# A transformer tower on one core: load queues and order of the first mix, and who splits the weights

## The chip, the core and the metric

The kernel runs on one core of one Trainium2 chip. The metric is device time in microseconds (us), the median of several runs. Every matmul runs on TensorE (PE); VectorE (DVE), ScalarE (ACT) and GpSimd (POOL) do the elementwise work, and SyncE (SP) issues the loads and stores.

## The reference, cut to what matters

```python
h = einsum('bhid,oi,od->bho', x, weighted_sum, weight)        # x: (4, 512, 256, 4), h: (4, 512, 256)
h = h + attention_block(layernorm(h))                          # rmsnorm, qkv, kernel attention exp(-t*t/2), proj,
                                                               # rmsnorm, conv1 (256->512), gelu, conv2, residuals
h = h + real(ifft(fft(layernorm(h)) @ w_freq)) + bias          # one 256x256 matrix once DFT and inverse are folded in
```

All data is float32. The first line is the "mix": for each of four batches b and each of four slices d, a 256x256 weight `weighted_sum * weight[:, d]` is multiplied with x[b, d], and the four are summed.

## The kernel before, in words

Precision is kept by splitting each operand of a product. ScalarE copies the float32 value to a rounded float32r ("hi"), VectorE or GpSimd subtracts it from the original ("lo"), and PE adds three products: hi x hi, lo x hi, hi x lo (`split_mm`, L250 to L254). Every product therefore needs a split of its weights and of its data beforehand, and in three queues.

The tokens are worked in four quarters b of 512. For each b the mix runs over d = 0 to 3; x[b, d] sits in a ring of four slots `x_ring[:, d]` (two halves i of 512 columns, the input channels) with `xhi_ring` and `xlo_ring` beside it. The mixed output has two halves o, one PSUM bank each (`TOK_BANK + o`), which ScalarE copies to `h` (`h_out`, L686). A round b on PE (L256) starts with both banks copied out. Between its parts PE does small jobs of the quarter before: `mean1` (L520, needs `hsum1`, L1075), `ss1` (the square sums, L276), and `bc1` (L288, broadcasts of two norms). Their chain is: `hsum1` (VectorE), mean (PE), `center1` (VectorE), `square1` (ScalarE, L695), `square_sum` (GpSimd, L992), `ss1` (PE), `stats1` (VectorE, L1090), `rn1_pow` (GpSimd, L966), `bc1` (PE), `rmsnorm1` and `layernorm1` (VectorE). After round 3 PE does the DFT products and then the attention and the convolutions.

The order of work on each engine is the order of the calls, written out by hand; each step waits on semaphores, and what stands behind a waiting step on its engine waits too. Queues in the stretch that is changed:

- SP (L219 to L240): `ws`, the first row of `w`, x[0,0], the other rows of `w`, x[0,1] to x[0,3], the vectors, x[1,0] to x[1,3] (each when the ring slot's lo split is done), the QKV weights once the last `wtok_lo` is ready, the DFT and frequency tables, the projection, x[2, :], then conv1, x[3, :], conv2.
- PE: 13 warm-up matmuls on constants (the trace counts each twice, as two passes), then `first_tok_mix(0..3)` (L500), which for each d waits for both splits of the weights before anything, and for lo of x.
- ScalarE: for each d the hi split of the weights `wtok_hi` (L670), then of the two halves of x (L680); x[1,0] to x[1,2]; then for each b `h_out`, x[b+1,3], `xn_split(b-1)`, `square1`, x[b+2, 0 to 2] (with the QKV hi split in round 0, conv1 in round 2, conv2 in round 3).
- VectorE: for each d the product that makes the weight chunk `wtok` (L1053), and the lo split of x (L1071); the lo split of the first weight chunk; later per b `hsum1`, `rmsnorm1(b-1)`, `layernorm1(b-1)`, `center1`, lo splits, `stats1`.
- GpSimd: the lo splits of weight chunks 1 to 3 (L939); scaling of the QKV and conv1 weights by a gain per row (L956); `square_sum` and `rn1_pow` per b; the lo split of the QKV, conv1 and conv2 weights (L964); the bias added to `u` (L979).

The weights pass through the buffer `stage`, the space of `wtok`: the next load waits for the lo split of the one before.

Of the kernel before, what the change touches and what calls it, by code (L numbers as in the profile page):

```python
# [31 lines left out]
F32 = mybir.dt.float32  # L32
# [35 lines left out]
WARM_UP = 13  # L68
# [4 lines left out]
def build(nc, x, ws, w, vec, qkv_w, proj_w, conv1_w, conv2_w, dft, freq, out):  # L73
    with ExitStack() as ctx:
# [90 lines left out]
        first_hi_ready, first_lo_ready = sem("first_hi_ready"), sem("first_lo_ready")  # L165
        x_in = [sem(f"x_in{s}") for s in range(D)]
        w_rest_in = sem("w_rest_in")
# [11 lines left out]
        wscaled, whi_ready, wlo_ready = sem("wscaled"), sem("whi_ready"), sem("wlo_ready")  # L179
# [33 lines left out]
        def _(sp):  # L213
            def load_x(b, d):
                if b >= 1:
                    sp.wait_ge(xlo_ready, D * (b - 1) + d + 1)
# [9 lines left out]
            for d in range(D):  # L226
                load_x(1, d)
            sp.wait_ge(wtok_lo_ready, D)
            sp.dma_start(stage[:, 0:CH * 3 * C], qkv_w).then_inc(qkv_in, 16)
            sp.dma_start(dft_sb.rearrange("p a c n -> p (a c n)"), dft).then_inc(dft_in, 16)  # L230
            sp.dma_start(freq_sb.rearrange("p a c n -> p (a c n)"), freq).then_inc(dft_in, 16)
            sp.dma_start(proj[:].rearrange("p c n -> p (c n)"), proj_w).then_inc(proj_in, 16)
            for d in range(D):
                load_x(2, d)
# [14 lines left out]
        def _(pe):  # L249
# [6 lines left out]
            def tok_mix(b, d, halves=range(CH)):  # L256

                pe.wait_ge(xlo_ready, D * b + d + 1)
# [241 lines left out]
            def first_tok_mix(d):  # L500

                pe.wait_ge(wtok_lo_ready, d + 1)
                order = [(i, o) for i in range(CH) for o in range(CH)]
                if d == D - 1:
                    pe.wait_ge(xlo_ready, d + 1)
                    order = [(i, o) for o in range(CH) for i in range(CH)]
                else:
                    pe.wait_ge(first_lo_ready, d + 1)
                for i, o in order:
                    if (i, o) == (1, 0):  # L510
                        pe.wait_ge(xlo_ready, d + 1)
                    wc = slice(i * C + o * P, i * C + o * P + P)
                    mm = split_mm(ps[:, TOK_BANK + o, :], wtok_hi[:, d, wc], wtok_lo[:, d, wc],
                                  xhi_ring[:, d, i * T:(i + 1) * T], xlo_ring[:, d, i * T:(i + 1) * T],
                                  d == 0 and i == 0, d == D - 1 and i == CH - 1)
                    if d == D - 1 and (i, o) == (CH - 1, 0):
                        mm.then_inc(tok_half0, 1)
                mm.then_inc(tok_chunk, 1)
# [147 lines left out]
        def _(act):  # L666
            def copy(dst, src, done):
                nc.scalar.activation(dst, src, ACT.Copy).then_inc(done, 1)  # L668

            def wtok_split(d):  # L670
                act.wait_ge(wtok_ready, d + 1)
                copy(wtok_hi[:, d, :], wtok[:, d, :], wtok_hi_ready)
# [7 lines left out]
            def first_x_split(d):  # L680

                act.wait_ge(x_in[d], 16)
                copy(xhi_ring[:, d, 0:T], x_ring[:, d, 0:T], first_hi_ready)
                copy(xhi_ring[:, d, T:2 * T], x_ring[:, d, T:2 * T], xhi_ready)
# [19 lines left out]
            def weight_split(n, dst, src):  # L704
                if n == CONV2:
                    act.wait_ge(c2_in, 16)
                else:
                    act.wait_ge(wscaled, n + 1)
                copy(dst, src, whi_ready)
# [105 lines left out]
            for d in range(D):  # L815
                wtok_split(d)
                first_x_split(d)
            for d in range(3):
                x_split(1, d)
            for b in range(B):  # L820
                h_out(b)
# [8 lines left out]
                square1(b)  # L830
                if b == 3:
                    weight_split(CONV2, c2_hi[:].rearrange("p c n -> p (c n)"), stage[:, 0:HT * C])
                if b + 2 < B:
                    x_split(b + 2, 0)
                if b + 2 < B:
                    x_split(b + 2, 1)
                if b == 0:
                    weight_split(QKV, qkv_hi[:].rearrange("p c n -> p (c n)"), stage[:, 0:CH * 3 * C])
                if b == 2:
                    weight_split(CONV1, c1_hi[:].rearrange("p c n -> p (c n)"), stage[:, 0:CH * HID])  # L840
                if b + 2 < B:
                    x_split(b + 2, 2)
# [9 lines left out]
            q_square(0, 1)  # L852
            q_exp(0)
# [63 lines left out]
        def _(pool):  # L917
# [19 lines left out]
            def wtok_lo_split(d):  # L937
                pool.wait_ge(wtok_hi_ready, d + 1)
                nc.gpsimd.tensor_tensor(wtok_lo[:, d, :], wtok[:, d, :], wtok_hi[:, d, :].bitcast(F32),  # L939
                                        ALU.subtract).then_inc(wtok_lo_ready, 1)  # L940

# [9 lines left out]
            def scale_weights(n, width, loaded):  # L951

# [513 lines left out]
```

## Time and profile before

| what | value |
|---|---|
| time before, median of 3 runs | 221.61 us (219.05 to 223.01) |
| span of the profiled execution | 220.5 us (no time of its own is given beside it) |
| median of the runs less that span | 1.1 us |
| PE busy | 207.0 us, 94% |
| DVE busy | 145.3 us, 66% |
| ACT busy | 108.3 us, 49% |
| POOL busy | 68.9 us, 31% |
| load sizes | x slice 512 KB, QKV 768, conv 512, frequency table 512, `ws` 256, DFT 256, projection 256, `w` 128 + 384 |

In the span the first 70 us are the four mixes, the rest is attention, convolutions and the last matrix. "Idle before" in a row is the time in which the engine stood still ahead of the instruction, with the one that released it.

### The profile page before, as it was taken

How to read it: one execution, taken by the hardware profiler on the slowest of the kernel's cores; microseconds unless marked ns; L12 is line 12 of the kernel's file. 1: busy time of each engine (PE TensorE's matmuls, PEld its weight loads, DVE VectorE, ACT ScalarE, POOL GpSimd, SP SyncE). 2: the span in 40 equal slices, each digit the busy share in tenths (PEclk: the TensorE clock that was granted, in tenths of full speed). 3: DMA queues.
4: the chain of work that ended last, by engine and by line, in shares of the span. 5: the costliest groups of instructions: out<-in, count | busy, mean ns of one | idle time of the engine just before them, and what ended most of it. 6: DMA issues, size and time to landing. Idle time of an engine off the chain costs nothing.

```text
span 220.5 us, 2832 instructions
## 1 busy us (share of the span) xinstructions
PE 207.0 (94%) x1058; PEld 170.3 (77%) x1058; DVE 145.3 (66%) x205; ACT 108.3 (49%) x149; POOL 68.9 (31%) x65
## 2 busy tenths in 40 slices
PE   8699998869989999899999999999999999999991
PEld 8487776558768887788988989897888788787780
DVE  1698428993833958845455347848757896974584
ACT  3566347254422606656148047598562748531531
POOL 3153339159068237700002103012021021042630
PEclk9799999997999999999999999999999999999999
DMA  5948960570002100000000000000000000200025
GB/s 161 394 160 259 401 244 3 194 282 3 0 0 55 42 3 1 0 3 0 0 0 0 3 0 1 3 0 0 1 0 3 0 0 1 95 3 0 0 95 190
DMA packets 4909, 14.34 MB, mean 65 GB/s; under 512 B 672, under 2 KB 800, under 8 KB 4896
## 3 DMA queue, kind: packets, MB, share of 16 engines
q1 hardware_dynamic: 4896, 14.17, 17.9%
q8 instruction: 8, 0.13, 0.2%
q14 instruction: 5, 0.04, 0.1%
HBM read 12.07 MB, written 2.10 MB: 64 GB/s over the span
## 4 chain that ended last, share of the span: by engine, by line
PE 54%; DVE 3%; issue 1%; ACT 1%; POOL 1%
PE ps L252 11%; PE ps L254 11%; PE ps L253 11%; PE ps L407 3%; PE ps L276 3%; PE ps L381 2%; PE ps L357 2%; PE ps L359 2%; PE ps L361 2%; PE ps L284 2%; PE ps L551 2%; PE ps L421 2%; PE ps L431 2%; DVE m_lo L1146 1%; POOL rn L990 1%
## 5 line engine op out<-in xcount | busy, mean ns | idle before, releaser
L668 ACT ACTIVATE xhi_ring<-x_ring 128x512 fp32r<-128x512 f32 (+1 forms) x36 | 27.2, 770 | 11.8 <-DMA x_ring<-x 8.1
L252 PE MATMUL ps<-xhi_ring,wtok_hi 128*128 128x512 f32 x64 | 27.9, 436 | 2.4 <-DVE xlo_ring L1071 2.1
L253 PE MATMUL ps<-xhi_ring,wtok_lo 128*128 128x512 f32 x64 | 26.4, 412 | 0.0
L254 PE MATMUL ps<-xlo_ring,wtok_hi 128*128 128x512 f32 x64 | 26.3, 411 | 0.0
L995 POOL TENSOR_TENSOR sq<-sq 128x512 f32<-128x512 f32 x8 | 12.2, 1524 | 40.1 <-ACT sq L783 24.2
L1064 DVE TENSOR_TENSOR xlo_ring<-x_ring,xhi_ring 128x1024 fp32r<-128x1024 f32 x12 | 15.7, 1311 | 7.1 <-ACT xhi_ring L668 7.1
L995 POOL TENSOR_TENSOR x_ring<-x_ring 128x512 f32<-128x512 f32 x4 | 5.1, 1286 | 45.0 <-ACT x_ring L760 45.0
L252 PEld LDWEIGHTS ps<-xhi_ring,wtok_hi 128*128 128x128 f32 x64 | 12.9, 201 | 6.3 <-issue 3.6
L990 POOL TENSOR_TENSOR rn<-st,minus_half 128x4 f32<-128x4 f32 x8 | 8.5, 1067 | 28.8 <-DVE st L1216 21.2
L770 ACT ACTIVATE x_ring<-ps,vecs 128x512 f32<-128x512 f32 x16 | 10.8, 676 | 9.5 <-PE ps L254 9.4
L253 PEld LDWEIGHTS ps<-xhi_ring,wtok_lo 128*128 128x128 f32 x64 | 12.7, 198 | 3.2 <-issue 0.7
L717 ACT ACTIVATE k<-ps 128x256 f32<-128x256 f32 x16 | 5.8, 383 | 19.1 <-PE ps L361 13.0
L254 PEld LDWEIGHTS ps<-xlo_ring,wtok_hi 128*128 128x128 f32 x64 | 12.8, 200 | 2.9
L1153 DVE COPY v<-ps 128x256 f32<-128x256 f32 x16 | 6.6, 421 | 12.1 <-ACT k L717 12.1
L252 PE MATMUL ps<-xn_hi,c_hi 128*128 128x512 f32 x32 | 13.6, 424 | 0.0
L1238 DVE TENSOR_TENSOR xlo_ring<-x_ring,xhi_ring 128x512 fp32r<-128x512 f32 x16 | 11.0, 688 | 3.9 <-ACT xhi_ring L668 3.8
L252 PE MATMUL ps<-xhi_ring,c_hi 128*128 128x512 f32 x32 | 13.2, 413 | 0.0
L972 POOL TENSOR_TENSOR rn<-st,minus_half 128x4 f32<-128x4 f32 x8 | 9.8, 1242 | 10.2 <-DVE st L1094 10.2
L357 PE MATMUL ps<-qkv_hi,xn_hi 128*128 128x512 f32 x32 | 12.9, 404 | 0.0
L254 PE MATMUL ps<-xlo_ring,c_hi 128*128 128x512 f32 x32 | 12.6, 395 | 0.0
L253 PE MATMUL ps<-xhi_ring,c_lo 128*128 128x512 f32 x32 | 12.6, 394 | 0.0
L254 PE MATMUL ps<-xn_lo,c_hi 128*128 128x512 f32 x32 | 12.6, 393 | 0.0
(138 smaller groups left out, 521.6 us busy)
## 6 DMA issues: line engine op xcount, KB each, us to landing
x_ring<-x SPq DMA_DIRECT2D x16, 512.0 KB, 6.0
out<-h SPq DMA_DIRECT2D x8, 256.0 KB, 2.4
wtok<-conv_w SPq DMA_DIRECT2D x2, 512.0 KB, 3.8
wtok<-qkv_w SPq DMA_DIRECT2D x1, 768.0 KB, 7.2
k<-freq SPq DMA_DIRECT2D x1, 512.0 KB, 9.5
v<-w SPq DMA_DIRECT2D x1, 384.0 KB, 6.0
hsum<-ws SPq DMA_DIRECT2D x1, 256.0 KB, 2.7
k<-dft SPq DMA_DIRECT2D x1, 256.0 KB, 6.1
```

What stands on the lines that cost most here:

```text
L252: nc.tensor.matmul(bank_ap, w_hi, m_hi_, start=first, stop=False)
L253: nc.tensor.matmul(bank_ap, w_lo, m_hi_, start=False, stop=False)
L254: return nc.tensor.matmul(bank_ap, w_hi, m_lo_, start=False, stop=last)
L276: mm = nc.tensor.matmul(ps[:, STAT_BANK, col + t:col + t + 1], squares[:, 0, t * P:(t + 1) * P], ones[:, 0:1], start=True, stop=True)
L357: nc.tensor.matmul(ps[:, bank, :], xn_hi[:, b, c, rows], qkv_hi[:, c, C:3 * C], start=(c == 0), stop=False)
L668: nc.scalar.activation(dst, src, ACT.Copy).then_inc(done, 1)
L770: nc.scalar.activation(g[:, j, :], ps[:, CONV1_BANK + (HT * b + j) % 2, :], ACT.Gelu, bias=vecs[:, V_CONV1B + j:V_CONV1B + j + 1]).then_in ...
L972: nc.gpsimd.tensor_tensor(rn1[:, cols], st1[:, cols], minus_half[:, cols], ALU.pow).then_inc(rn1_ready, 1)
L990: nc.gpsimd.tensor_tensor(rn[:], st[:], minus_half[:, 0:TT], ALU.pow).then_inc(done, 1)
L995: nc.gpsimd.tensor_tensor(squares[:, 0, :], squares[:, 0, :], squares[:, 1, :], ALU.add).then_inc(done, 1)
L1064: nc.vector.tensor_tensor(xlo_ring[:, d, :], x_ring[:, d, :], xhi_ring[:, d, :].bitcast(F32), ALU.subtract).then_inc(xlo_ready, 1)
L1238: nc.vector.tensor_tensor(glo[:, b % 2, j, :], g[:, j, :], ghi[:, b % 2, j, :].bitcast(F32), ALU.subtract).then_inc(gelo_ready, 1)
```

## The change: first loads and mix, weight splits

SP's queue now begins with x[0,0] in two halves, then the rest of `w`, x[0,1] to x[0,3], the vectors, x[1, :] and x[2, :]. ScalarE issues `ws` in two halves, the first row of `w`, and later, after its split of the first mix, the QKV weights (ahead of the split of x[1,0]) and the tables and projection (behind it). PE warms up with 10 matmuls; its first mix goes through units of one half i of one slice d: hi x hi for both output halves, then hi x lo, then lo x hi, with a wait ahead of each pair. All lo splits of weights are VectorE's. The scaling of QKV and conv1 is folded into the hi split (ScalarE, scale operand) and into the lo split (VectorE, one operation per half of the rows). The bias on `u` goes to ScalarE. In the rounds, `center1` comes ahead of `layernorm1`, the split of x[b+2,0] ahead of `square1`, and that of x[b+1,2] at the head of the next round.

```diff
-WARM_UP = 13
+WARM_UP = 10
@@ sync
-            sp.dma_start(ws_sb[:], ws).then_inc(ws_in, 16)
-            sp.dma_start(w_bc[:, 0:1, :].rearrange("p d o -> p (d o)"), w[:, 0:C]).then_inc(w_in, 16)
-            load_x(0, 0)
+            for i in range(CH):
+                sp.dma_start(x_ring[:, 0, i * T:(i + 1) * T], x[0, 0, :, i * T:(i + 1) * T]).then_inc(
+                    first_x_in if i == 0 else x_in[0], 16)
             sp.dma_start(w_bc[:, 1:D, :].rearrange("p d o -> p (d o)"), w[:, C:D * C]).then_inc(w_rest_in, 16)
...
+            for b in (1, 2):
+                for d in range(D):
+                    load_x(b, d)
             sp.wait_ge(wlo_ready, QKV + 1)
             sp.dma_start(stage[:, 0:CH * HID], conv1_w).then_inc(c1_in, 16)
@@ tensor, first_tok_mix(d), for each half i
+                    pe.wait_ge(first_xhi_ready, unit)
+                    for o in range(CH):
+                        nc.tensor.matmul(ps[:, TOK_BANK + o, :], wtok_hi[:, d, wc[o]], xhi,
+                                         start=(d == 0 and i == 0), stop=False)
+                    pe.wait_ge(first_xlo_ready, unit)
+                    for o in range(CH):
+                        nc.tensor.matmul(ps[:, TOK_BANK + o, :], wtok_hi[:, d, wc[o]], xlo, start=False, stop=False)
...
@@ scalar
+            def weight_hi(n, dst, src, width, loaded):
+                act.wait_ge(loaded, 16)
+                act.wait_ge(gains_ready, 3)
+                for c in range(CH):
+                    nc.scalar.activation(dst[:, c, :], src[:, c * width:(c + 1) * width], ACT.Copy,
+                                         scale=gain[:, 2 * n + c:2 * n + c + 1]).then_inc(whi_ready, 1)
+            def u_bias(b):
+                act.wait_ge(u_ready, b + 1)
+                for c in range(CH):
+                    a = u[:, c, b * T:(b + 1) * T]
+                    nc.scalar.activation(a, a, ACT.Identity, bias=gbias[:, c:c + 1]).then_inc(ub_ready, 1)
...
+            act.dma_start(ws_sb[:, 0:C], ws[:, 0:C]).then_inc(ws_in, 16)
+            act.dma_start(w_bc[:, 0:1, :].rearrange("p d o -> p (d o)"), w[:, 0:C]).then_inc(w_in, 16)
+            act.dma_start(ws_sb[:, C:CH * C], ws[:, C:CH * C]).then_inc(ws_rest_in, 16)
+            first_x_split(0, 0)
+            first_wtok_split(0)
+            first_x_split(0, 1)
+            first_wtok_split(1)
+            for d in range(1, D):
+                wtok_split(d)
+                first_x_split(d, 0)
+                first_x_split(d, 1)
+            act.wait_ge(wtok_lo_ready, D - 1)
+            act.dma_start(stage[:, 0:CH * 3 * C], qkv_w).then_inc(qkv_in, 16)
+            x_split(1, 0)
+            act.dma_start(dft_sb.rearrange("p a c n -> p (a c n)"), dft).then_inc(dft_in, 16)
+            act.dma_start(freq_sb.rearrange("p a c n -> p (a c n)"), freq).then_inc(dft_in, 16)
+            act.dma_start(proj[:].rearrange("p c n -> p (c n)"), proj_w).then_inc(proj_in, 16)
+            x_split(1, 1)
             for b in range(B):
+                if b + 1 < B:
+                    x_split(b + 1, 2)
                 h_out(b)
...
                 if b + 2 < B:
                     x_split(b + 2, 0)
+                square1(b)
...
+                if b >= 1:
+                    u_bias(b - 1)
+            c2_split()
@@ gpsimd: wtok_lo_split, scale_weights, weight_lo, u_bias taken out
@@ vector
+            def weight_lo(n, dst, hi, src, width):
+                for c in range(CH):
+                    dve.wait_ge(whi_ready, CH * n + c + 1)
+                    last = nc.vector.scalar_tensor_tensor(
+                        out=dst[:, c, :], in0=src[:, c * width:(c + 1) * width],
+                        scalar=gain[:, 2 * n + c:2 * n + c + 1], in1=hi[:, c, :].bitcast(F32),
+                        op0=ALU.mult, op1=ALU.subtract)
+                last.then_inc(wlo_ready, 1)
...
+            first_wtok_build(0)
+            first_x_lo_split(0, 0)
+            first_wtok_build(1)
+            first_wtok_lo_split(0)
+            first_x_lo_split(0, 1)
+            first_wtok_lo_split(1)
+            wtok_build(1)
+            first_x_lo_split(1, 0)
+            wtok_lo_split(1)
+            wtok_build(2)
+            first_x_lo_split(1, 1)
+            first_x_lo_split(2, 0)
+            wtok_lo_split(2)
+            wtok_build(3)
+            first_x_lo_split(2, 1)
+            first_x_lo_split(3, 0)
+            wtok_lo_split(3)
+            first_x_lo_split(3, 1)
+            x_lo_split(1, 0)
+            x_lo_split(1, 1)
...
             v_copy(0, 1)
+            c2_lo_split()
             m_join()
```

## Rows read from the trace of the kernel before

**Rows 1.** The page's engine table: busy us, share of the span, instructions.

```profile
PE 207.0 (94%) x1058; PEld 170.3 (77%) x1058; DVE 145.3 (66%) x205; ACT 108.3 (49%) x149; POOL 68.9 (31%) x65
```

**Rows 2.** Timeline of PE: start us, us, instruction, [idle before]; landmarks of the rounds.

```profile
8.12 0.58 PE L252 MATMUL ps<-xhi_ring,wtok_hi 128*128 128x512 f32 x1 [2.08 <-DVE xlo_ring L1071]
...
20.25 0.39 PE L253 MATMUL ps<-xhi_ring,wtok_lo 128*128 128x512 f32 x1
20.47 0.39 PE L254 MATMUL ps<-xlo_ring,wtok_hi 128*128 128x512 f32 x1
21.16 0.47 PE L252 MATMUL ps<-xhi_ring,wtok_hi 128*128 128x512 f32 x1 [0.29 <-ACT h L668]
...
36.37 0.48 PE L252 MATMUL ps<-xhi_ring,wtok_hi 128*128 128x512 f32 x1
...
54.86 0.48 PE L252 MATMUL ps<-xhi_ring,wtok_hi 128*128 128x512 f32 x1
...
69.48 1.95 PE L320 MATMUL ps<-k 128*128 128x128 f32 x16
```

**Rows 3.** Timeline of PE: the gaps of rounds 2 and 3, the slow matmuls.

```profile
40.29 1.12 PE L525 MATMUL ps<-hsum,mean_w 128*128 128x512 f32 x2 [0.93 <-DVE hsum L1078]
...
47.35 1.02 PE L276 MATMUL ps<-ones,sq 128*128 128x1 f32 x8 [1.81 <-POOL sq L995]
...
50.51 0.63 PE L253 MATMUL ps<-xhi_ring,wtok_lo 128*128 128x512 f32 x1
50.94 0.63 PE L254 MATMUL ps<-xlo_ring,wtok_hi 128*128 128x512 f32 x1
...
63.52 1.02 PE L276 MATMUL ps<-ones,sq 128*128 128x1 f32 x8 [0.69 <-POOL sq L995]
```

**Rows 4.** Windows: from:to, us, busy by engine, granted PE clock, DMA share, GB/s.

```profile
6.00:8.10 2.10, 0.04 (x1) 0.01 (x1) 0.82 (x2) 1.15 (x2) 0.00 (x0) 1.00 1.03 371
8.10:12.00 3.90, 3.88 (x10) 3.07 (x11) 3.35 (x7) 2.73 (x6) 1.74 (x2) 0.56 0.95 379
```

**Rows 5.** Timelines of POOL and DVE: sum of squares, split, sum of h.

```profile
28.16 1.28 POOL L995 TENSOR_TENSOR sq<-sq 128x512 f32<-128x512 f32 x1
...
35.88 3.80 POOL L964 TENSOR_TENSOR qkv_lo<-wtok,qkv_hi 128x1536 fp32r<-128x1536 f32 x1
...
36.25 3.98 DVE L1078 TENSOR_TENSOR hsum<-h 128x512 f32<-128x512 f32 x1
...
54.90 0.90 DVE L1078 TENSOR_TENSOR hsum<-h 128x512 f32<-128x512 f32 x1 [2.20 <-ACT h L668]
```

**Rows 6.** The page's DMA issues: count, KB each, median us to landing.

```profile
x_ring<-x SPq DMA_DIRECT2D x16, 512.0 KB, 6.0
...
v<-w SPq DMA_DIRECT2D x1, 384.0 KB, 6.0
```

**Rows 7.** Timeline of DVE: lo splits of x in the first mix.

```profile
7.28 1.29 DVE L1071 TENSOR_TENSOR xlo_ring<-x_ring,xhi_ring 128x512 fp32r<-128x512 f32 x2 [1.28 <-ACT xhi_ring L668]
...
10.46 3.07 DVE L1071 TENSOR_TENSOR xlo_ring<-x_ring,xhi_ring 128x512 fp32r<-128x512 f32 x2 [0.55 <-ACT xhi_ring L668]
```

**Rows 8.** Timeline of ACT: table load, h of quarter 0, x[2,0].

```profile
0.78 1.28 ACT L668 ACT_TABLE_LOAD   x1 [0.78 <-PEq L1460]
...
20.43 1.07 ACT L668 ACTIVATE h<-ps 128x512 f32<-128x512 f32 x2
...
30.45 1.06 ACT L668 ACTIVATE xhi_ring<-x_ring 128x1024 fp32r<-128x1024 f32 x1 [3.11 <-DMA x_ring<-x]
```

**Rows 9.** Timeline of SP's queue: the third and fourth of four issues in a row.

```profile
19.05 0.43 SPq L231 DMA_DIRECT2D k<-freq  x1
19.53 1.56 SPq L232 DMA_DIRECT2D proj<-proj_w  x1
```

**Rows 10.** PE's waits: who for whom, us in total, times, longest.

```profile
PE ps L390 <- DVE ksum_masked L1167: 0.6, 1, 0.6
```

**Rows 11.** Timeline of ACT: the squares of k in the second attention batch.

```profile
91.04 0.64 ACT L717 ACTIVATE k<-ps 128x256 f32<-128x256 f32 x2
```

More of the change, by code:

```diff
@@ L500, in first_tok_mix @@
             def first_tok_mix(d):
[L502 to L517, printed above, removed]
+                for i in range(CH):
+                    unit = CH * d + i + 1
+                    xhi, xlo = (r[:, d, i * T:(i + 1) * T] for r in (xhi_ring, xlo_ring))
+                    wc = [slice(i * C + o * P, i * C + o * P + P) for o in range(CH)]
+                    if d == 0:
+                        pe.wait_ge(first_whi_ready, i + 1)
+                    else:
+                        pe.wait_ge(wtok_hi_ready, d)
+                    pe.wait_ge(first_xhi_ready, unit)
[5 more added lines that the diff above has]
+                        nc.tensor.matmul(ps[:, TOK_BANK + o, :], wtok_hi[:, d, wc[o]], xlo, start=False, stop=False)
+                    if d == 0:
+                        pe.wait_ge(first_wlo_ready, i + 1)
+                    else:
+                        pe.wait_ge(wtok_lo_ready, d)
+                    for o in range(CH):
+                        mm = nc.tensor.matmul(ps[:, TOK_BANK + o, :], wtok_lo[:, d, wc[o]], xhi, start=False,
+                                              stop=(d == D - 1 and i == CH - 1))
+                        if d == D - 1 and i == CH - 1 and o == 0:
+                            mm.then_inc(tok_half0, 1)
@@ L678, in x_split, with first_x_split @@
                 copy(xhi_ring[:, d, :], x_ring[:, d, :], xhi_ready)
[L680 to L684, printed above, removed]
+            def first_x_split(d, i):
+                if d == 0 and i == 0:
+                    act.wait_ge(first_x_in, 16)
+                else:
+                    act.wait_ge(x_in[d], 16)
+                copy(xhi_ring[:, d, i * T:(i + 1) * T], x_ring[:, d, i * T:(i + 1) * T], first_xhi_ready)
             def h_out(b):
@@ L852, in _ @@
             q_square(0, 1)
+            u_bias(3)
             q_exp(0)
@@ L1009, in _ @@
             constants()
-            for d in range(1, D):
-                wtok_lo_split(d)
             gains()
-            pool.wait_ge(gains_ready, 3)
-            scale_weights(QKV, 3 * C, qkv_in)
             for b in range(B):
@@ L1047, in _, with first_wtok_build @@
         def _(dve):
+            def first_wtok_build(i):
+                dve.wait_ge(ws_in if i == 0 else ws_rest_in, 16)
+                if i == 0:
+                    dve.wait_ge(w_in, 16)
+                nc.vector.tensor_tensor(wtok[:, 0, i * C:(i + 1) * C], ws_sb[:, i * C:(i + 1) * C], w_bc[:, 0, :],
+                                        ALU.mult).then_inc(first_w_built, 1)
             def wtok_build(d):
@@ L1323, in _ @@
                     x_lo_split(b + 2, 1)
+                if b == 0:
+                    weight_lo(QKV, qkv_lo, qkv_hi, stage, 3 * C)
                 if b == 1:
                     neg_b()
-                if b + 2 < B:
-                    x_lo_split(b + 2, 2)
+                if b == 2:
+                    weight_lo(CONV1, c1_lo, c1_hi, stage, HID)
             v_copy(0, 0)
             v_copy(0, 1)
+            c2_lo_split()
             m_join()
```

145 lines of the change are left out of this document (49 added, 96 removed).

## The prediction

> **What bounds the kernel now.** I read the engine table of the page first. TensorE (PE) is busy 94% of a 220.5 us span [rows 1], so a saving counts only where it takes away a wait of PE, a stretch at its lower clock, or the front of the span. Then PE's timeline, which gives the landmarks [rows 2]: the first real matmul starts at 8.12 us, the first mix ends after 20.47 (matmuls follow each other every 0.22 us), round 1 starts at 21.16, round 2 at 36.37, round 3 at 54.86, the DFT products at 69.48. A round is 48 matmuls of 512 columns with the mean, square-sum and broadcast steps of the quarter before. The rounds take 15.2, 18.5 and 14.6 us although their PE work is the same. The rows at PE's gaps [rows 3] tell why. Round 3 contains one idle time, 0.69 before the square sums (L276): 14.6 - 0.7 = 13.9 us is the floor of a round. Round 2 holds 0.93 idle before the mean (L525), 1.81 idle before the square sums, and then a spell in which matmuls start every 0.43 us instead of 0.22: about eight of them, 8 x 0.2 = 1.6 us. That is 4.35 us over the floor, nearly its whole excess of 4.6. The windows show the same level at the start: granted clock 0.56 from 8.1 to 12.0, after 2.1 us with PE empty [rows 4]. Half is the 1.2 GHz level, 1.00 the 2.4 GHz one.
>
> The two waits of round 2 have one origin [rows 5]. VectorE's sum L1078 takes 3.98 us, against 0.90 a round later. It ends just after GpSimd's 3.80 us split of the QKV weights (L964) does. Everything behind it on VectorE is late by about 3 us: the centering, the square, GpSimd's sum of squares, and with it PE's square sums. The Trainium skill states this as a rule (page "SBUF — State Buffer", section "SBUF: two separate sides"): VectorE and GpSimd hold a shared port pair for a whole instruction, also when a VectorE operation has both inputs in SBUF, and the other waits. The trace agrees: 3.98 against 0.90 us.
>
> **Term 1, the first mix.** The change loads half of x(0,0) first, splits the first weight chunk in halves, shortens the warm-up from 13 to 10 and lets PE start on the high parts. PE's start moves from 8.1 to about 5: both operands are first small transfers. But no one needs that start. What counts is when round 1 can begin, and it needs h copied out of PSUM by ScalarE. Step by step: the second to fourth w rows are issued third on SP now, about 1.7, behind the same bytes as before; with the 6.0 us that they took [rows 6] they land at about 7.7. From there VectorE builds a weight chunk (0.65 for 512 columns, half of the pair at 7.28 in [rows 7]), ScalarE splits it (0.6) and then the first x half (0.54 each, [rows 8]), VectorE does x low (0.65), weight low (0.6), next build. That is 3.1 us per chunk and more than PE's 12 x 0.22 = 2.7. Builds end at 8.4, 11.5, 14.6; the last x low half ends at 14.6 + 1.2 + 0.65 + 0.6 + 0.6 = 17.65, and PE's first mix at 18.6. VectorE gets three weight splits from GpSimd (3 x 0.6 = 1.9), and loses the lock waits: its pair in [rows 7] that took 3.07 against 1.29 is 1.8 of them.
>
> ScalarE now waits for the last weight split (17.1), issues the QKV load (0.47, the spacing of SP's issues, [rows 9]; it could be nothing), copies x(1,0) to 18.6 while its sequencer issues three more loads (1.4, to 18.95), then x(1,1) and x(1,2) at 1.06 each less the 0.1 by which neighbours overlap, and only then h: 18.95 + 1.92 = 20.9, first half of h at 21.4. Round 1 starts at 21.4 against 21.16: **+0.25**. Bounds: 19.4 if the issues cost ScalarE nothing and the w rows land 1 us earlier; 22.5 if one issue stalls as SP's fourth did (1.56, [rows 9]), and a further 1.3 if ScalarE's table load [rows 8] goes ahead of its first issues.
>
> **Term 2, round 1.** Before: 15.2. After: floor 13.9, and two costs. PE stands idle from 18.6 to 21.4. Idle times of 1.81 and 2.1 us were followed by a spell at the low level, 0.93 was not [rows 3, 4]; the gap could be shorter than 2.8, so I take half of the 1.6, 0.8. And ScalarE's split of x(2,0) now stands ahead of the square of quarter 0. Before, it waited for its transfer until 30.45 [rows 8], with the weights ahead in one queue. x(2,0) is now issued around 19.8, with 1.8 MB of weights and the 0.5 MB of x(1,3) open. All of that and itself, 2.8 MB at the 379 GB/s of [rows 4], is 7.4 us, from 18.6 to 26; if the two queues share evenly it is there at 24; at worst it is 30.4 as now. PE comes to the square sums 30 x 0.22 + 1.1 = 7.7 (1.1 is a third of what the floor holds beside 48 x 0.22) after the round's start, at 29.1, or 29.9 with that 0.8; split, square and GpSimd sum (1.06 + 1.06, [rows 8], + 1.3, [rows 5]) must begin by 26.5. With a landing at 27.1, the middle of 24 and 30.4, PE waits 0.6. Round 1: 13.9 + 0.8 + 0.6 = 15.3: **+0.1**. GpSimd's scaling of the QKV weights, which stood ahead of its sum, is gone, so the wait that was there needs no term.
>
> **Term 3, round 2.** No weight split is left on GpSimd, so the sum is back at 0.9, and the centering goes ahead of the layer norm (one operation of 1024 columns earlier). Both waits and the spell go. The new work is on others: ScalarE scales and splits QKV in two pieces of 768 columns (1.06 x 1.5 = 1.6 us), VectorE takes its low parts in two operations of 768 columns (1.5 times the 0.65 each), both ahead of the round and in time. What is late next is GpSimd's sum, which can still meet a VectorE split; round 3 shows this wait without a weight split ahead of it, 0.69, so between 0 and 0.69, and I take 0.35: 14.25 against 18.5, **-4.25**. If the x(3,0) load behind conv1's is late (x loads land 6.0 us after the issue in the median, [rows 6]), up to 1 us comes back.
>
> **Term 4, round 3.** CONV1 splits move likewise, cover is ample. 14.6 to 14.25: **-0.35**.
>
> **Term 5, after the rounds.** The CONV2 low split (2 x 0.6) goes before the join on VectorE, and the copies of v behind it are later by up to 1.2; GpSimd's split of the same weights is no longer beside the join, and I count nothing for the two together. On ScalarE the last u bias (2 x 0.54) is put ahead of the exponential and of the next squares of k at 91.04 [rows 11]. Behind those squares stand the v copies, the mask and PE's transpose, where PE waits 0.6 us already [rows 10]. All 1.1 arrives there. Bounds 0 (if something else is later) and 2.3 (both edits in full), plus a spell of 1.6 if the idle reaches 2: **+1.05**. The other u biases lie in idle time of ScalarE. From 100 us on nothing changes and PE is full, so a gain is kept.
>
> **Sum.** +0.25 + 0.1 - 4.25 - 0.35 + 1.05 = -3.2 us. The profiled span is 220.5; the median of the runs is 221.6, so the sum gives a span of 217.3 and a time of 218.4.
>
> **Rivals.** (a) The early start survives: w lands a microsecond earlier, the issues cost ScalarE nothing, round 1 starts at 19.9 (-1.5), there is no spell (-0.8), x(2,0) is in time (-0.6), the bias finds slack (-0.9). 218.4 - 3.8 = 214.6. For it: the x halves are first in their queue, and the issue is the sequencer's work, not the engine's. Against: the ping-pong of 3.1 us per chunk.
> (b) Slower: x(2,0) lands as late as now, at 30.4. Its split, the square and the sum end at 33.9, PE has waited 4 us since 29.9 and falls to the low level (1.6): 5.6 instead of 0.6, and the 0.8 is still paid. 218.4 + 5.0 = 223.4. Slower than before from a landing at 29.7 on, where wait and spell have eaten the 3.2. For it: before, x(2,0) did land that late, with the same bytes open [rows 8]. Against: half of the bytes in front of it would be enough to be in time. The Trainium skill says so of two queues (page "DMA: Bandwidth & Descriptors", section "Issuing engines are not separate DMA queues"): they end on the same 16 engines and interleave, and only issue time is saved. By that rule x gains nothing from a queue of its own; before, every transfer is on one queue, so no row bears on it.
> (c) The cut of the waits is real but the VectorE-bound order gives most of it back (x low and weight low now share VectorE throughout, as in term 1): about 2 us lost over rounds 1 and 2, 220.4.
>
> **Numbers.** Forecast 0.50 (alone 216 to 220.5), (a) 0.27, (b) 0.12, (c) 0.11. The range of 8 in 10 reaches into (a) and (b): 212.8 to 222.8. About 2% is what a measurement of this kernel can tell, 4.4 us: faster means under 217.2: (a) nearly whole (0.25) and 0.15 of the forecast, 0.40; slower, over 226, needs (b) and a late table load, 0.05; the rest, 0.55, is within 2%.
>
> **What would show it.** Term 1: PE's first matmul near 5, the start of round 1 at 21.4, with ScalarE's h copy right behind two x splits. Term 2: PE's clock below 1 after 21, a wait of the square sums on GpSimd's sum under 1 us. Term 3: L1078 near 0.7 us in every round, round 2 near 14.2. Term 5: a wait near 93 (minus the shift) of 1.6. A start of round 1 before 20 makes the prediction wrong to the fast side; a ScalarE wait for x(2,0) of over 3 us to the slow side.

## The result: 1.8% slower, and the profile after

The changed kernel takes 225.29 us (median of 4 runs, 223.41 to 226.57), the kernel before 221.02; the ratio is 1.018, with a 95% interval of 1.013 to 1.024. Forecast were 218.4 us and a range of 212.8 to 222.8. Here and below the ratios go by the fast runs alone, so they are not the quotients of the medians beside them. The profiled execution has a span of 222.9 us (its time is 224.64) against 220.5.

The page's engine table of the changed kernel, and PE's waits (who for whom, us in total, times, longest):

```profile
PE 208.7 (94%) x1052; PEld 170.8 (77%) x1052; DVE 144.4 (65%) x211; ACT 114.5 (51%) x160; POOL 45.8 (21%) x47
```

```profile
PE ps L250 <- ACT h L674: 2.8, 1, 2.8
PE ps L274 <- POOL sq L1009: 2.0, 3, 0.7
PE ps L388 <- DVE ksum_masked L1192: 1.6, 1, 1.6
```

GpSimd gave up 23 us of work, ScalarE took 6. PE's long wait for the square sums is gone (three of 0.6 to 0.7 are left), but two new ones stand in the list: 2.8 for h, and 1.6 where it was 0.6 [rows 10]. The landmarks on PE's timeline, to be laid beside [rows 2]:

```profile
7.24 1.19 PE L510 MATMUL ps<-xhi_ring,wtok_hi 128*128 128x512 f32 x2 [1.54 <-issue]
...
20.19 0.62 PE L520 MATMUL ps<-xhi_ring,wtok_lo 128*128 128x512 f32 x2
...
23.59 0.47 PE L250 MATMUL ps<-xhi_ring,wtok_hi 128*128 128x512 f32 x1 [2.77 <-ACT h L674]
...
33.74 1.05 PE L274 MATMUL ps<-ones,sq 128*128 128x1 f32 x8 [0.59 <-POOL sq L1009]
...
39.67 0.48 PE L250 MATMUL ps<-xhi_ring,wtok_hi 128*128 128x512 f32 x1
...
54.58 0.48 PE L250 MATMUL ps<-xhi_ring,wtok_hi 128*128 128x512 f32 x1
...
69.21 1.95 PE L318 MATMUL ps<-k 128*128 128x128 f32 x16
...
93.75 0.44 PE L388 MATMUL ps<-ident,kv_masked 128*128 128x128 f32 x2 [1.61 <-DVE ksum_masked L1192]
```

Windows of the changed kernel (from:to, us, busy by engine, granted PE clock, DMA share, GB/s): rounds 1 to 3, and the stretch behind the wait at 93.75.

```profile
23.59:39.67 16.08, 15.49 (x67) 12.14 (x67) 9.28 (x11) 8.49 (x11) 5.16 (x3) 0.89 0.51 197
39.67:54.58 14.91, 14.06 (x69) 11.00 (x67) 11.84 (x13) 9.04 (x12) 5.74 (x3) 1.00 0.45 170
54.58:69.21 14.63, 13.94 (x70) 11.11 (x68) 8.80 (x11) 6.35 (x9) 4.67 (x3) 1.00 0.12 38
...
96.00:100.00 4.00, 4.00 (x14) 3.14 (x14) 1.11 (x3) 1.57 (x3) 0.00 (x0) 0.57 0.00 0
```

| part | before | after | difference | forecast |
|---|---|---|---|---|
| start of round 1 | 21.16 | 23.59 | +2.4 | +0.25 |
| round 1 | 15.2 | 16.1 | +0.9 | +0.1 |
| round 2 | 18.5 | 14.9 | -3.6 | -4.25 |
| round 3 | 14.6 | 14.6 | 0.0 | -0.35 |
| from there to the end | 151.0 | 153.7 | +2.7 | +1.05 |
| span | 220.5 | 222.9 | +2.4 | -3.2 |

The gain was real and in its place. Three losses outweighed it: round 1 starts late, and a stretch of low clock follows each of the two waits of PE (0.89 over round 1, 0.57 from 96 to 100). The kernel before has two such stretches as well, after its first matmul [rows 4] and in round 2 (0.66 from 48 to 52), and the mean granted clock of both profiles is 0.983. So between these two profiles the low clock was moved, not added, and their 2.4 us are not a matter of the mean clock.

Why round 1 is late shows on the timelines of VectorE, ScalarE and its queue (ACTq):

```profile
6.26 0.43 DVE L1049 TENSOR_TENSOR wtok<-hsum,v 128x256 f32<-128x256 f32 x1 [6.26 <-DMA v<-w]
...
9.20 0.69 DVE L1056 TENSOR_TENSOR wtok<-hsum,v 128x512 f32<-128x512 f32 x1
...
12.32 0.69 DVE L1056 TENSOR_TENSOR wtok<-hsum,v 128x512 f32<-128x512 f32 x1
...
15.44 0.68 DVE L1056 TENSOR_TENSOR wtok<-hsum,v 128x512 f32<-128x512 f32 x1
```

```profile
18.67 0.33 ACTq L852 DMA_DIRECT2D wtok<-qkv_w  x1
19.11 1.06 ACT L674 ACTIVATE xhi_ring<-x_ring 128x1024 fp32r<-128x1024 f32 x1 [1.28 <-DVE wtok_lo L1068]
...
20.13 0.73 ACTq L856 DMA_DIRECT2D proj<-proj_w  x1
20.96 2.00 ACT L674 ACTIVATE xhi_ring<-x_ring 128x1024 fp32r<-128x1024 f32 x2 [0.78 <-PE ps L520]
22.87 1.06 ACT L674 ACTIVATE h<-ps 128x512 f32<-128x512 f32 x2
...
28.26 1.06 ACT L674 ACTIVATE xhi_ring<-x_ring 128x1024 fp32r<-128x1024 f32 x1 [2.30 <-DMA x_ring<-x]
```

The builds of the whole weight chunks (slices 1 to 3) are 3.12 us apart, as worked out (3.1). But the first of them begins at 9.20, not 7.75. ScalarE stands idle 1.28 us until the last low split of the weights, then issues, splits x[1,0], stands 0.78 more while the issues end (20.13 + 0.73 = 20.86), splits two more slices, and copies h at 22.87. For the 0.78 the view names PE, but the product that this split waits for was over by 14.9; where ScalarE has nothing to issue (the later loads on SP, below), it splits x[1,0] and x[1,1] without a stop, by 20.29. Before, the copy of h began at 20.43 [rows 8]. PE itself ends the first mix at 20.8, as before the change: its earlier start gained nothing at the other end. (Round 1 starts on the first of the two banks, when that one is copied out, not when both are.)

### The profile page after: what moved, and what is told of

Read it like the earlier page. It is cut to its first block, busy times and chain, and to the rows that moved or that the text cites. A ratio compares the mean times of both kernels' runs of the same rounds, so it can differ in the third digit from the quotient of the medians.

```text
span 222.9 us, 2826 instructions
## 1 busy us (share of the span) xinstructions
PE 208.7 (94%) x1052; PEld 170.8 (77%) x1052; DVE 144.4 (65%) x211; ACT 114.5 (51%) x160; POOL 45.8 (21%) x47
## 3 DMA queue, kind: packets, MB, share of 16 engines
q10 hardware_dynamic: 1008, 2.23, 2.7%
## 4 chain that ended last, share of the span: by engine, by line
PE 54%; DVE 2%; ACT 2%; issue 1%; POOL 1%
PE ps L250 11%; PE ps L252 11%; PE ps L251 11%; PE ps L405 3%; PE ps L274 3%; PE ps L379 2%; PE ps L355 2%; PE ps L359 2%; PE ps L357 2%; PE ps L429 2%; PE ps L282 2%; PE ps L557 2%; PE ps L419 2%; POOL rn L1004 1%; DVE v L1178 1%
## 5 line engine op out<-in xcount | busy, mean ns | idle before, releaser
L1009 POOL TENSOR_TENSOR sq<-sq 128x512 f32<-128x512 f32 x8 | 13.2, 1648 | 65.6 <-ACT sq L711 41.4
L250 PE MATMUL ps<-xhi_ring,wtok_hi 128*128 128x512 f32 x48 | 21.2, 442 | 2.8 <-ACT h L674 2.8
L251 PE MATMUL ps<-xhi_ring,wtok_lo 128*128 128x512 f32 x48 | 19.4, 404 | 0.0
L252 PE MATMUL ps<-xlo_ring,wtok_hi 128*128 128x512 f32 x48 | 19.3, 402 | 0.0
L1073 DVE TENSOR_TENSOR xlo_ring<-x_ring,xhi_ring 128x1024 fp32r<-128x1024 f32 x12 | 14.5, 1218 | 1.6 <-ACT xhi_ring L674 1.6
L1004 POOL TENSOR_TENSOR rn<-st,minus_half 128x4 f32<-128x4 f32 x8 | 8.5, 1066 | 28.8 <-DVE st L1241 21.2
L250 PEld LDWEIGHTS ps<-xhi_ring,wtok_hi 128*128 128x128 f32 x48 | 9.3, 194 | 5.6 <-DVE xlo_ring L1073 3.2
L250 PE MATMUL ps<-xn_hi,c_hi 128*128 128x512 f32 x32 | 13.6, 424 | 0.0
L359 PE MATMUL ps<-qkv_hi,xn_lo 128*128 128x512 f32 x32 | 13.0, 407 | 0.0
L357 PE MATMUL ps<-qkv_lo,xn_hi 128*128 128x512 f32 x32 | 13.0, 405 | 0.0
L992 POOL TENSOR_TENSOR rn<-st,minus_half 128x4 f32<-128x4 f32 x8 | 10.9, 1371 | 9.1 <-DVE st L1119 9.1
```

Of the source, the lines that this page charges most:

```text
L250: nc.tensor.matmul(bank_ap, w_hi, m_hi_, start=first, stop=False)
L251: nc.tensor.matmul(bank_ap, w_lo, m_hi_, start=False, stop=False)
L252: return nc.tensor.matmul(bank_ap, w_hi, m_lo_, start=False, stop=last)
L357: nc.tensor.matmul(ps[:, bank, :], xn_hi[:, b, c, rows], qkv_lo[:, c, C:3 * C], start=False, stop=False)
L359: mm = nc.tensor.matmul(ps[:, bank, :], xn_lo[:, b, c, rows], qkv_hi[:, c, C:3 * C], start=False, stop=(c == CH - 1))
L992: nc.gpsimd.tensor_tensor(rn1[:, cols], st1[:, cols], minus_half[:, cols], ALU.pow).then_inc(rn1_ready, 1)
```

## The experiments

Ratios are to the kernel before, measured beside each, with 95% intervals. The changed kernel stands at 1.018.

**The last bias late.** Edit to the changed kernel, ScalarE:

```diff
-            u_bias(3)
             q_exp(0)
...
                 q_exp(b)
+                if b == 1:
+                    u_bias(3)
```

> The changed kernel with one thing moved: the last u bias goes on ScalarE behind the exponential of q in attention batch 1 instead of ahead of that of batch 0. Theory: the 1.2 us of the bias delay the squares of k, the v copies and the mask, PE waits 1.6 us instead of 0.6 near 94 us and then runs six matmuls at the low level; both go, about 1.05 + 1.6 = 2.6 us less than the changed kernel, some 0.6% above the kernel before. Rival: the wait comes from VectorE (the split of m, 1.97 us, and the conv2 low split ahead of the join), then the mask is as late as before and the time stays within 0.5 us of the changed kernel.

Measured: 222.81 us, 1.010 (1.006 to 1.014). PE's timeline at the wait, and the window with the clock, of this kernel:

```profile
92.18 0.44 PE L388 MATMUL ps<-ident,kv_masked 128*128 128x128 f32 x2 [0.58 <-DVE ksum_masked L1193]
```

```profile
92.00:96.00 4.00, 3.82 (x23) 3.48 (x24) 1.68 (x5) 0.83 (x2) 0.00 (x0) 0.82 0.00 0
```

The wait is back at 0.58 from 1.61, the predicted 1.03 us. So the bias ahead of the squares of k was its cause, not VectorE. The low clock, however, is still there in this profile (0.82, and 0.75 from 96 to 100), and the mean granted clock of all ten runs is 0.982 to 0.984, no better than the changed kernel's. With h first (next run) the profile has no such spell behind a wait of 1.61. The wait of 1.6 is therefore neither needed nor enough for that spell. The expectation was right on the wait and missed on the clock.

**h ahead of the splits of x.** Edit to the changed kernel, ScalarE:

```diff
-            x_split(1, 1)
             for b in range(B):
+                if b == 0:
+                    h_out(0)
+                    x_split(1, 1)
                 if b + 1 < B:
                     x_split(b + 1, 2)
-                h_out(b)
+                if b >= 1:
+                    h_out(b)
```

> The changed kernel with ScalarE's copy of h of quarter 0 ahead of the high splits of x[1,1] and x[1,2]. Theory: the 2.8 us in which PE stands before round 1 are those two splits standing ahead of h; round 1 starts near 21.2 instead of 23.6, and with a gap of 0.5 us there is no spell at the low clock: 2.4 + 1.6 = 4 us, less up to 1.5 us that x[1,1] is then late, so 2.5 to 4 us less than the changed kernel. Rival: the start of the round is set by the low splits on VectorE, which only move the wait to the second slice: under 1 us less.

Measured: 223.06 us, 1.011 (1.003 to 1.019). Round 1 starts at 22.18 (1.4 earlier), not at 21.2: PE's first mix ends at 20.95, and ScalarE's issues at 21.39. The two splits now come behind h, VectorE's low splits behind them, and the sum of h behind those, on PE's list of waits:

```profile
PE ps L531 <- DVE hsum L1106: 1.3, 1, 1.3
PE ps L250 <- ACT h L674: 1.2, 1, 1.2
```

The 1.4 us are given back as a wait of 1.3: the rival was right on the work. What the run did gain, 0.7% or 1.6 us, fits the clock, which in its profile is 1.00 from 22 to 30 us, with PE's idle time cut in two pieces. This is argued, not shown: the profiled run is the fastest of the four, with a mean clock of 0.998, and the other three have 0.976 to 0.991.

**The splits alone.** The kernel before, with `scale_weights`, `weight_lo` and `u_bias` taken off GpSimd and `weight_hi`, `weight_lo`, `c2_split`, `c2_lo_split`, `u_bias` put on ScalarE and VectorE where their predecessors stood; loads, first mix and orders as before.

> The kernel before with only the weight splits, their scaling and the u bias moved from GpSimd to ScalarE and VectorE; loads, first mix and order of the rounds as before. Theory: round 2 loses its two waits and its low-clock spell (-3.6 us as in the changed kernel), and the late bias costs 1.05 + 1.6 near 94: about 1 us less than the kernel before, ratio 0.995. Rival: the gain of round 2 needs the new order (centering first), and the moved splits make VectorE late by themselves: slower than before by 1 us or more.

Measured: 219.68 us, 0.992 (0.987 to 0.997). In its profile PE waits 1.60 us ahead of the transpose, at 88.36, and the clock stays at 1.00 behind it. So the wait came as expected and the spell, in this profile, did not.

**The splits alone, bias late.** The same with the edit of the first run.

> The same as the splits-only kernel, with the last u bias late as in the first run. Theory: only the gain of round 2 is left, 3.6 us less than the kernel before, ratio 0.984. Rival as above: no faster than the kernel before.

Measured: 216.87 us, 0.984 (0.976 to 0.992). This is a version that beats both kernels. Its rounds, in windows:

```profile
21.17:34.77 13.60, 13.60 (x66) 11.10 (x67) 8.49 (x11) 8.35 (x11) 4.21 (x3) 1.00 0.74 279
34.77:49.29 14.52, 13.83 (x69) 11.03 (x68) 12.20 (x13) 8.22 (x12) 5.14 (x3) 1.00 0.49 181
49.29:63.89 14.60, 13.91 (x69) 11.11 (x68) 8.13 (x11) 6.72 (x10) 4.67 (x3) 1.00 0.12 38
```

Round 1 is 1.6 us shorter than before, round 2 4.0, and nothing of the new front or of the new orders is in this kernel. So the weight splits alone make the gain. The rest of the change costs 1.018 - 0.984 = 3.4%: 2.6% for the front and the orders (1.018 - 0.992), 0.8% for the place of the last bias. Not all of the gain is waits taken away. The four runs here have mean clocks of 0.991 to 1.000, those of the kernel before beside them 0.976 to 0.998; at 0.998 the one takes 217.16 us and the other 219.12 and 219.49, so about 2 of the 4 us are left at the same clock.

**Weights first.** Edit to the changed kernel: ScalarE's three first loads go to SP, ahead of x[0,0].

```diff
@@ sync
+            sp.dma_start(ws_sb[:, 0:C], ws[:, 0:C]).then_inc(ws_in, 16)
+            sp.dma_start(w_bc[:, 0:1, :].rearrange("p d o -> p (d o)"), w[:, 0:C]).then_inc(w_in, 16)
+            sp.dma_start(ws_sb[:, C:CH * C], ws[:, C:CH * C]).then_inc(ws_rest_in, 16)
             for i in range(CH):
```

> The changed kernel with the three first weight loads back on SP's queue, ahead of x[0,0]. Theory: on ScalarE's queue the 128 KB of w took 4.9 us to land because they interleave with everything that SP has open; ahead of x on one queue they land after about 2.5 us each, the first weight chunk is built near 4.3 instead of 6.3, and round 1 starts about 1 to 2 us earlier than 23.6 (x then lands later, about 5.5, and is the second bound): 1 to 2 us less than the changed kernel. Rival: the later builds wait for the second to fourth rows of w anyway, so that round 1 starts within 0.5 us of 23.6.

Measured: 226.2 us, 1.026 (1.020 to 1.033); round 1 starts at 23.87. VectorE's timeline:

```profile
4.05 0.43 DVE L1049 TENSOR_TENSOR wtok<-hsum,v 128x256 f32<-128x256 f32 x1 [4.05 <-DMA v<-w]
6.16 0.69 DVE L1079 TENSOR_TENSOR xlo_ring<-x_ring,xhi_ring 128x512 fp32r<-128x512 f32 x1 [1.69 <-ACT xhi_ring L677]
...
9.12 0.69 DVE L1056 TENSOR_TENSOR wtok<-hsum,v 128x512 f32<-128x512 f32 x1
```

The weights are there 2.2 us earlier, x is then the late one, and the second chunk is built at 9.12 against 9.20. My expectation fell. The start of round 1 is where the rival put it, but not for its reason: the second build did not wait for the other rows of w, it stood behind VectorE's work on the first slice, which waited for x. The front needs both operands before its chain goes on, whichever comes last.

**x waits for w.** Edit: `sp.wait_ge(w_in, 16)` ahead of SP's first load.

> The changed kernel with SP's loads of x held back until the first row of w has landed; ScalarE's three loads run alone. If w was late from interleaving with x, it lands near 3.8 (2.5 us after its issue, as before); if ScalarE's queue is slow by itself, it still lands near 6. Round 1 then starts later by about 2 us either way, since x comes late.

Measured: 227.94 us in one run, and the first product on VectorE:

```profile
4.05 0.42 DVE L1050 TENSOR_TENSOR wtok<-hsum,v 128x256 f32<-128x256 f32 x1 [4.05 <-DMA v<-w]
```

The same load on the same ScalarE queue is used at 4.05 when x isn't in flight, at 6.26 when it is. ScalarE's queue isn't slow; the loads share. The Trainium skill says it ("DMA: Bandwidth & Descriptors", "Issuing engines are not separate DMA queues"): transfers of all issuing engines interleave on the same 16 DMA engines. The trace agrees, 6.26 against 4.05 us. Round 1 starts at 25.90, 2.3 us later, as expected.

**A filler in the first idle time.** Edit to the changed kernel, PE, between `first_tok_mix` and round 1:

```diff
+            for _ in range(7):
+                nc.tensor.matmul(ps[:, DFT_V_BANK, 0:P], mean_w[:], mean_w[:], start=True, stop=True)
```

> The changed kernel with seven more warm-up matmuls on constants between the first mix and round 1, where PE stands 2.8 us for h. Theory: the idle stretch is what drops the clock, so with the filler the granted clock stays at 1.00 after 23 us: 1.7 us less than the changed kernel, and the start of round 1 unmoved. Rival: the spell comes from the thin work of the first mix as a whole or from elsewhere, and stays; no change of the time.

Measured: 224.53 us, 1.017 (1.007 to 1.027), not to be told from the changed kernel. The windows:

```profile
24.00:28.00 4.00, 4.00 (x16) 2.97 (x17) 1.52 (x3) 1.34 (x2) 0.00 (x0) 1.00 1.04 417
...
96.00:100.00 4.00, 4.00 (x10) 3.07 (x10) 1.09 (x3) 1.44 (x2) 0.00 (x0) 0.50 0.00 0
```

The spell behind the first mix is gone (after 1.41 us idle instead of 2.77), the one behind 94 us isn't, and a single place was not enough to show in the time. The four runs differ in their clock, 0.976 to 0.997; the one at 0.997 took 221.85 us.

**Two fillers.** The same, and four such matmuls ahead of `kv_turn(0)`, the transpose near 94 us, behind waits that let them use their PSUM bank.

> The changed kernel with matmuls on constants in both idle times of PE: seven before round 1, four ahead of the transpose near 94 us. Theory: idle time of PE is what drops the clock in both places; the profile shows 1.00 from 21 us on and the time is 1.7 to 3.4 us less than the changed kernel (ratio about 1.003 to 1.01), with both waits still there. Rival: the spell near 95 has another source (the run with the bias late had it with a wait of 0.58 only, that with h first had none with 1.61), such as the many short matmuls there, and then it stays in some or all runs.

Measured: 221.86 us, 1.010 (1.005 to 1.014), 0.9% or 1.9 us less than the changed kernel. In the windows:

```profile
24.00:28.00 4.00, 4.00 (x18) 2.96 (x17) 1.56 (x3) 1.06 (x1) 0.00 (x0) 1.00 1.04 416
...
96.00:100.00 4.00, 4.00 (x23) 3.42 (x22) 2.24 (x3) 2.88 (x5) 0.00 (x0) 1.00 0.01 4
```

Round 1 starts at 23.59 and the transpose comes 2.0 us after the start of the last product, as before; only PE's idle time was filled, from 2.77 to 1.31 and from 1.61 to 0.71. The mean granted clock of its ten runs is 0.990 to 1.000, that of the changed kernel's four 0.977 to 0.983. So a part of what the changed kernel loses is clock, and filling PE's idle time gives it back although everything that PE waits for comes as late as before. The intervals of the two ratios just touch, at 1.013 and 1.014.

**Three steps set back.** The changed kernel with weights first, h first and the bias late.

> The changed kernel with three things set back together: first weight loads on SP ahead of x, h of quarter 0 ahead of the two splits of x, last u bias late. Theory: the units of the first mix and the new orders of the rounds are then worth about as much as the order before, time within 1.5 us of the kernel with the splits alone and the bias late (ratio 0.984 to the kernel before, so 0.98 to 0.99). Rival: the units by operand are themselves slower, as VectorE and ScalarE hand over to each other for every chunk (3.1 us a chunk against 2.7 on PE): ratio above 0.99.

Measured: 221.25 us, 1.000 (0.996 to 1.004). The rival holds in its ratio: with all three mended, the new front and orders are still 1.6% behind the splits alone with the bias late. Its waits:

```profile
PE ps L534 <- DVE hsum L1107: 1.4, 1, 1.4
PE ps L253 <- ACT h L677: 1.3, 1, 1.3
```

Round 1 starts at 22.02 and takes 16.1 us with the clock at 1.00, against 21.17 and 13.6 with the splits alone and the bias late: 3.35 us, most of the 4.4 between the two medians. The two waits above show where most of it goes. The copy of h begins at 21.27, when ScalarE's last issue ends (21.23), and the sum of h stands behind the low splits of the two slices that now come after h. That the 3.1 us per chunk cost anything, as the rival had it, isn't shown.

**The later loads on SP.** Edit to the changed kernel: the QKV, DFT, frequency and projection loads go behind x[1, :] on SP, which waits for the last weight split; ScalarE neither waits nor issues there.

> The changed kernel with the four later loads (QKV, DFT, frequency table, projection) back on SP, so that ScalarE goes on to x[1,0] without waiting for the last low split of the first weights. Theory: round 1 is late because ScalarE reaches h 2.4 us later than before, of which the wait for the split (1.3 us idle) and the hand-over of x[1,1] behind the three issues (0.8 us idle) are 2.1; round 1 starts near 21.8 instead of 23.6 (1.5 to 2 us less), with the spell at the low clock less likely. Rival: x[1,2] isn't there or VectorE is the later one, then round 1 starts within 0.5 us of 23.6.

Measured: 227.92 us, 1.036 (1.030 to 1.042). Round 1 starts at 22.31, 1.3 earlier, near what was expected, and yet the kernel is the slowest of those with more than one run. ScalarE's timeline and PE's waits:

```profile
30.59 1.06 ACT L680 ACTIVATE xhi_ring<-x_ring 128x1024 fp32r<-128x1024 f32 x1 [5.98 <-DMA x_ring<-x]
```

```profile
PE ps L280 <- POOL sq L1010: 5.2, 3, 3.8
```

x[2,0] lands behind the weights in the one queue, its split stands ahead of the square, and PE waits 3.8 us. This is rival (b) of the prediction, nearly to its size (4 us). In the changed kernel the second queue keeps it away: x[2,0] is taken at 28.26, before the square could start in any case. The prediction had argued under (b) that x gains nothing from a queue of its own. These two kernels say otherwise: x is taken 2.3 us earlier.

**The same, bias late.**

> The same as the kernel with the four later loads on SP, with the last u bias late too. Theory: both late steps of ScalarE are mended; 1.5 to 2 us for round 1, 1.05 for the bias, and up to 3.4 of low clock: ratio to the kernel before 0.995 to 1.005. Rival: below 0.99, then the new front costs nothing by itself; above 1.008, then something else in the front is the cost.

Measured: 225.73 us, 1.024 (1.017 to 1.031): above 1.008, so something else, and it is the wait for x[2,0] again.

**x ahead of the square, in the kernel with the splits alone and the bias late.** Edit, ScalarE:

```diff
-                square1(b)
                 if b + 2 < B:
                     x_split(b + 2, 0)
+                square1(b)
```

> The kernel with the splits alone and the bias late, all loads on SP, with the split of x[b+2,0] ahead of the square of quarter b on ScalarE, as the changed kernel has it. Theory: x[2,0] lands near 30 behind the weights in the one queue, the square sums of round 1 wait about 3 to 4 us for it and the clock falls after that: 4 to 5.5 us slower than without the move, ratio 1.002 to 1.01. Rival: what made round 1 long in the changed kernel with the later loads on SP was the new front, and here the move costs under 1 us, ratio below 0.99.

Measured: 223.95 us, 1.015 (1.007 to 1.022), 7 us more than without the move. ScalarE's timeline and PE's waits:

```profile
29.01 1.06 ACT L668 ACTIVATE xhi_ring<-x_ring 128x1024 fp32r<-128x1024 f32 x1 [5.13 <-DMA x_ring<-x]
```

```profile
PE ps L276 <- POOL sq L989: 5.3, 3, 3.9
```

The mechanism is as expected with no new front at all, and the price above what I had put (up to 5.5): 3.9 of wait, 1.7 of low clock behind it (0.77 from 32.5 to 40), and a spell near 95 (0.79 from 92 to 100) that the kernel without the move doesn't show. One swap of two lines makes the best kernel slower than the kernel before.

**Centering first, in the same kernel.** Edit, VectorE: `center1(b)` between `rmsnorm1(b - 1)` and `layernorm1(b - 1)`.

> The kernel with the splits alone and the bias late, with the centering ahead of the layer norm on VectorE in each round, as the changed kernel has it. Theory: in rounds 2 and 3 the centering isn't what the square sums wait for in the end (the wait of 0.69 stands in both kernels), so the time stays within 0.5 us of that kernel, ratio to the kernel before 0.984. Rival: the order is worth the 1.2 us of the norm in each round, ratio 0.98 or less.

Measured: 216.78 us, 0.976 (0.972 to 0.980). The ratio says 0.8% better, the medians of the two kernels (216.87 and 216.78, not measured side by side) say nothing, and the intervals overlap at 0.976 to 0.980. In its profile, which is of its slowest run (218.83), round 2 takes 14.91 us, as in the changed kernel, not 14.52, and round 1 takes 15.5, not 13.6, with a wait of 1.11 for GpSimd's `rn`. Whether the order gains anything is left open; it beats both kernels too.

## Why the prediction was wrong

**Term 1, the front, missed by 2.2 us, and it is the step that failed.** The chain was right in its links: 3.1 us per chunk (3.12 measured), one ScalarE issue before x[1,0], x[1,1] behind three more, h behind two splits. Its start wasn't. I let the first weight and the first x half be there in time for PE to start near 5, called them small, and took only the arrival of the other w rows, 7.7, as the bound. But the two are in flight together, now with x first. The x half was there at 4.45. Used at 6.26, w set everything behind: first low split of x at 6.61, the second build at 9.20. The runs with w first and with x held back show that neither order mends this: one of the two is late. Of the 2.2 us, 1.5 are this start (the last low split of the weights ended at 18.64, where I had 17.1), 0.4 the three issues (they ended at 20.86, where I had 18.95), and the rest the time from the copy of h to PE's first product (0.72, where I had 0.5). The early start of PE, at 7.24 instead of 5, was worth nothing, as said.

**Term 2** gave the size of the wait for the square sums (0.59; forecast 0.6), but by luck: they did not wait for x[2,0]. These are ScalarE, VectorE and GpSimd in round 1 of the changed kernel:

```profile
30.31 1.06 ACT L711 ACTIVATE sq<-u 128x1024 f32<-128x1024 f32 x1 [0.99 <-DVE u L1112]
```

```profile
30.19 2.35 DVE L1073 TENSOR_TENSOR xlo_ring<-x_ring,xhi_ring 128x1024 fp32r<-128x1024 f32 x2
```

```profile
31.45 2.23 POOL L1009 TENSOR_TENSOR sq<-sq 128x512 f32<-128x512 f32 x1 [18.39 <-ACT sq L711]
```

The split of x[2,0] was over at 29.32, 1.2 us later than forecast, and ScalarE then stood 0.99 us for the centering. What held PE was GpSimd's sum, 2.23 us beside VectorE's two low splits instead of 1.3: it ended 1.14 us after they did (32.54, 33.68). It ends 1.14 after them as well with h first, with two fillers and with the three steps set back, where x and the square come at other times and PE waits 0.59 to 0.63. Only where the later weights stand ahead of x[2,0] in SP's queue did x[2,0] itself set the time. The term took half of the price of the low clock; the profile has it whole, 1.7 us. Halving was a hedge, not a reading: the idle time was 2.77, longer than both rows that had been followed by a spell [rows 3, 4]. Two smaller things: the floor of 13.9 is 0.3 too high for round 1, which takes 13.60 with PE never idle (the splits alone, bias late), and in rival (b) the landing from which the kernel is slower than before comes out at 28.6 by its own numbers, not 29.7.

**Term 3** was right in mechanism: the sum of h is 0.69 us long at 39.71, where it was 3.98 [rows 5]. It came out 0.7 smaller: the wait for the square sums stayed at 0.69, of which I had taken half, in rounds 2 and 3 (this is also term 4, 0.0 instead of -0.35), and round 2 is 14.9 with the new order and 14.5 with the old one.

**Term 5** was exact on the wait: 1.61 against 0.56, 1.05 more. The spell of low clock, which I had named as a bound for an idle time of 2, came too and cost 1.6. That the longer wait brought it is not shown: with the bias late the wait is gone and the spell is not.

All the sizes erred to the same side: 2.2 + 0.8 + 0.7 + 0.35 + 1.6 = 5.6, the difference between -3.2 and +2.4 in the span. The other 1.3 us between 218.4 and 225.29 lie outside the sum: the profiled run took 1.7 us more than its span, where I had added 1.1, and the median is 0.65 above it. Rival (b) had the right sign but not the cause: its wait of PE for x[2,0] appears only where that load stands behind the weights in one queue. The front alone would not have left the range; the front and the two spells together did. The range treated them as independent, and no run shows whether they are.

**Open.** Why the profile of the run with the bias late has a spell near 95 us after a wait of 0.58, and the run with h first and the splits alone none after 1.61 and 1.60. In the changed kernel the transposes and 16 products of 8 columns, 2 us in all, stand between the wait and the spell. The same kernel shows different mean clocks from run to run (the kernel before 0.976 to 0.998), so one profile doesn't settle where a spell comes. That filling PE's idle time lifts the clock is shown for both places together, not what sets it off in each. The cost of the units by operand by themselves, apart from the order of VectorE's and ScalarE's work that they bring, was not run alone.

## What to carry to other kernels

Look for which step the next stage really waits for before moving an engine's start: PE began the first mix earlier here and nobody was waiting for it, while the copy of the result stood behind work that had been added ahead of it on ScalarE. A split that waits for a transfer, put ahead of a step of the dependent chain, is a bet on the landing time: the same two lines put no wait on PE's path with two queues and 3.9 us with one. A size that comes out right is not yet a mechanism: look in the trace at what the step waited for. And a forecast that contains a new idle time of PE should carry the low clock behind it as a cost of its own, in full or not at all: behind the 2.77 us it cost 1.7, and behind waits of 1.6 it came in one kernel and not in another.

## What the runs showed of the hardware that I had not expected

- Two loads of 128 and 256 KB, first on two queues, share: w was used at 6.26 us beside x and at 4.05 without it. On one queue with w first, x is the late one (5.50 instead of 4.45).
- A GpSimd instruction can hold VectorE up for most of its own length: the sum of h took 3.98 us beside the split of 3.80 [rows 5], and takes 0.69 in the same place without it. Taking 23 us of work off GpSimd shortened round 2 by 3.6 to 4 us. As the Trainium skill has it ("SBUF — State Buffer", "SBUF: two separate sides"), a split with two SBUF inputs on VectorE holds GpSimd up in the same way. The trace agrees: the sum of squares takes 2.2 us beside such splits and 1.3 alone. It ends 1.14 us after the split beside it in round 2 (47.04, 48.18) as in round 1, and the 0.69 us that PE waits in rounds 2 and 3 stand behind it:

```profile
45.94 2.24 POOL L1009 TENSOR_TENSOR sq<-sq 128x512 f32<-128x512 f32 x1 [7.87 <-ACT sq L711]
...
75.47 1.29 POOL L1009 TENSOR_TENSOR sq<-sq 128x512 f32<-128x512 f32 x1 [8.41 <-ACT sq L711]
```

- ScalarE went on with x[1,0] (19.11 to 20.17) while its queue issued three loads (19.13 to 20.86): an issue costs it time only when the next instruction stands behind it.
- PE's clock: cutting two idle times, from 2.77 to 1.31 us and from 1.61 to 0.71, with matmuls that nobody needs was worth 1.9 us.
